# Sending the lags to DRAM later and loading feed-forward weights ahead of the Toeplitz rows, in a post-norm sequence block on one core

**Trace summary.** The page is one execution under the profiler, slowest core; times in us unless marked ns, Lnnn a source line. Parts: engine busy times, 40 slices in busy tenths (PEclk is TensorE's granted clock), DMA queues, the critical chain, the costliest instruction groups (busy, mean ns, idle before and its releaser), DMA issues.

```text
span 178.9 us, 2526 instructions
## 1 busy us (share of the span) xinstructions
PE 165.1 (92%) x790; PEld 133.3 (75%) x790; DVE 125.0 (70%) x258; ACT 99.0 (55%) x163; POOL 79.7 (45%) x88
## 2 busy tenths in 40 slices
PE   6079999899999999999999999999999999999960
PEld 2067758475798887688888888888888888889960
DVE  1024999999999999796353998675369985332651
ACT  0144059901113522954738997486999987773320
POOL 1000669999999899495020542204007640000221
PEclk9999999999999999999999999999999999999998
DMA  4959893201000000000000000010000100000021
GB/s 127 321 143 330 317 406 90 59 0 42 20 0 4 0 0 0 2 0 4 0 2 0 0 0 4 0 59 0 0 4 2 59 2 0 4 0 0 0 91 33
DMA packets 6158, 9.49 MB, mean 53 GB/s; under 512 B 832, under 2 KB 4224, under 8 KB 6144
## 3 DMA queue, kind: packets, MB, share of 16 engines
q1 hardware_dynamic: 5712, 8.86, 14.5%
q10 hardware_dynamic: 432, 0.45, 0.8%
HBM read 8.23 MB, written 1.07 MB: 52 GB/s over the span
## 4 chain that ended last, share of the span: by engine, by line
PE 73%; DVE 9%; POOL 5%; ACT 3%; issue 3%; DMA 3%; ACTq 1%; POOLq 0%; DVEq 0%
PE psum L841 43%; PE psum L801 12%; PE psum L800 6%; POOL xs_b L405 4%; DMA dcol<-in_dd 3%; DVE tok L582 3%; DVE prod_a L597 2%; PE psum L788 2%; PE psum L877 2%; PE psum L768 2%; PE psum L817 1%; DVE prod_b L597 1%; DVE xs_a L597 1%; PE psum L767 1%; PE psum L775 1%
## 5 line engine op out<-in xcount | busy, mean ns | idle before, releaser
L841 PE MATMUL psum<-hidden,wr 128*128 128x512 f32 (+1 forms) x312 | 67.6, 372 | 0.0
L841 PEld LDWEIGHTS psum<-hidden,wr 128*128 128x128 f32 x312 | 54.2, 189 | 9.7
L656 DVE TENSOR_TENSOR hidden<-ring,hidden 128x512 fp32r<-128x512 f32 x36 | 27.0, 764 | 23.3 <-ACT hidden L543 23.3
L523 ACT ACTIVATE ring<-psum,scales 128x512 f32<-128x512 f32 x44 | 29.8, 687 | 18.8 <-PE psum L841 18.4
L543 ACT ACTIVATE hidden<-ring 128x512 fp32r<-128x512 f32 x44 | 26.7, 629 | 2.7 <-DVE ring L650 2.2
L417 POOL TENSOR_TENSOR kv<-tok,k 128x512 f32<-128x512 f32 x16 | 16.7, 1070 | 19.2 <-PE psum L801 16.8
L616 DVE TENSOR_REDUCE y<-qy 128x64 f32<-128x512 f32 x32 | 20.9, 679 | 0.1
L607 DVE TENSOR_TENSOR qy<-psum,tok 128x512 f32<-128x512 f32 x32 | 20.9, 682 | 0.0
L423 POOL TENSOR_TENSOR hidden<-ring,hidden 128x512 fp32r<-128x512 f32 x8 | 11.8, 1485 | 18.7 <-ACT hidden L543 18.7
L801 PE MATMUL psum<-kv,toep 128*128 128x256 f32 x64 | 19.0, 379 | 0.0
L383 POOL TENSOR_SCALAR rstd<-mv 128x4 f32<-128x4 f32 (+1 forms) x9 | 2.5, 274 | 36.3 <-DVE mv L689 29.9
(11 more groups left out here) (92 smaller groups left out, 243.2 us busy)
## 6 DMA issues: line engine op xcount, KB each, us to landing
w<-in_w SPq DMA_DIRECT2D x4, 704.0 KB, 9.5
toep<-lags_out SPq DMA_DIRECT2D x4, 512.0 KB, 5.8
tok<-in_x SPq DMA_DIRECT2D x4, 256.0 KB, 2.8
xT<-in_xT SPq DMA_DIRECT2D x3, 256.0 KB, 6.1
out_x<-tok SPq DMA_DIRECT2D x3, 256.0 KB, 2.0
spec<-in_spec SPq DMA_DIRECT2D x1, 385.0 KB, 5.0
xT<-in_xT SPq DMA_DIRECT2D x2, 128.0 KB, 3.8
out_x<-tok SPq DMA_DIRECT2D x2, 128.0 KB, 2.6
```

What stands on the lines that cost most here:

```text
L523: nc.scalar.activation(ring_of(b), src, func, scale=scale).then_inc(act_ready, 1)
L656: v.tensor_tensor(t[:, 1, b[2], :], ring_of(b), t[:, 0, b[2], :].bitcast(F32), ALU.subtract)\
L841: ins = nc.tensor.matmul(out, wt, xt, start=(i == 0), stop=(i == len(todo) - 1))
```

**Timings so far.**

| | us |
|---|---|
| median of 3 executions | 180.66 |
| lowest, highest | 180.31, 181.46 |
| the profiled execution's own time | 180.65 |
| its span (first to last instruction in the profile) | 178.9 |
| PE busy, share of the span | 165.1, 92% |
| DVE busy | 125.0, 70% |
| ACT busy | 99.0, 55% |
| POOL busy | 79.7, 45% |

**Task.**

```
q, k, v = (einsum('bld,ed->bel', u, W) + b)          # three projections
k  = irfft(rfft(ssm_k_kernel) * rfft(k))[:l] + ssm_k_D[:, None] * k
kv = k (heads, i) * v (heads, j)                     # outer product in each head, 16 heads
y  = irfft(rfft(kv) * rfft(ssm_kernel))[:l] + kv * D
y  = (q * y).sum(axis=1)
x  = layernorm(u + y @ Wo.T + bo)
h  = silu(x @ w1 * s1) * (x @ w2 * s2)               # 128 -> 512
h  = gelu(h @ h1 * s3); h = gelu(h @ h2 * s4)        # 512 -> 512, twice
x  = layernorm(x + h @ w3 * s5)                      # 512 -> 128
```

**Change tried.** ACT no longer waits for `lags_ready` ahead of its list. The write of `lags` to DRAM is issued inside the list, behind the reversal of input piece 2 (`xrev 2`). SP issues the five small arrays and the four segments of `w` right behind the input pieces, and waits for `lags_stored` and issues the four `toep` loads after them. On PE the wait for `back_ready` moves from in front of the first to in front of the second matmul of each `qkv` step. The order of the compute instructions of every engine is the same.

```diff
@@ sync
                 if i == 2:
                     sp.dma_start(idft[:], a["idft"]).then_inc(loaded["idft"], 16)
-
-            sp.wait_ge(lags_stored, 16)
-            for i in range(4):
-                rows = bass.AP(tensor=lags_out, offset=QH * i * (P - 1 + L), ap=[[1, P], [P - 1 + L, QH], [1, L]])
-                sp.dma_start(toep[:, QH * i:QH * (i + 1)], rows).then_inc(loaded[f"toep{i}"], 16)
             for t, name in ((woT, "woT"), (scales, "scales"), (s3, "s3")):
                 sp.dma_start(t[:], a[name]).then_inc(loaded["small"], 16)
             for t, name in ((bo, "bo"), (s3_row, "s3_row")):
@@
             for i in range(SEGS):
                 sp.dma_start(w[:, i * SEG:(i + 1) * SEG], a["w"][:, i * SEG:(i + 1) * SEG])\
                     .then_inc(loaded[f"w{i}"], 16)
+
+            sp.wait_ge(lags_stored, 16)
+            for i in range(4):
+                rows = bass.AP(tensor=lags_out, offset=QH * i * (P - 1 + L), ap=[[1, P], [P - 1 + L, QH], [1, L]])
+                sp.dma_start(toep[:, QH * i:QH * (i + 1)], rows).then_inc(loaded[f"toep{i}"], 16)
             for c in range(CHUNKS):
@@ scalar
             act.dma_start(kd[P - 32:, :], a["kd"]).then_inc(loaded["kd"], 16)
-            act.wait_ge(const_ready, 4)
-            act.wait_ge(lags_ready, 1)
-            act.dma_start(lags_out.ap(), lags[:]).then_inc(lags_stored, 16)
 
             for s in act_steps:
@@ scalar, xrev
                     nc.scalar.activation(xTb[:, lo:hi, :], xT[:, lo:hi, ::-1], ACT.Copy).then_inc(back_ready, 1)
+                    if s[1] == 2:
+                        act.wait_ge(lags_ready, 1)
+                        act.dma_start(lags_out.ap(), lags[:]).then_inc(lags_stored, 16)
@@ tensor, qkv
                     out = into(s)[:, 0:3 * P]
+
+                    nc.tensor.matmul(out[:, 2 * P:], xT[:, t, :], wqkv[:, 2 * P:], start=True, stop=True)
                     pe.wait_ge(back_ready, nth["xrev", piece])
-
-                    nc.tensor.matmul(out[:, 2 * P:], xT[:, t, :], wqkv[:, 2 * P:], start=True, stop=True)
                     nc.tensor.matmul(out[:, 0:2 * P], xTb[:, t, :], wqkv[:, 0:2 * P], start=True, stop=True)\
                         .then_inc(made["qkv"], 1)
```

**Outcome.** Run time went down by 3.1%.

The changed kernel takes 175.21 us in the median of 5 executions, the kernel before beside it 181.15; the ratio is 0.969, with a 95% interval of 0.966 to 0.972 (single executions far above the others, as the one of 177.97 us, are left out of this ratio and of those further down). The forecast was 175.2 us.

What follows compares the result with a forecast made beforehand. The prediction took the moment at which `spec` starts on PE, 14.41 us, as the bound. From 180.65 us it took 5.56 for the earlier start and added 0.1 for a wait at `xbo 1`: 175.2 us, range 174.2 to 177.6.

Steps and rivals of the forecast that it cites:

- The write of the lags leaves the head of ACT: On ACT, the table load runs from 3.03 us, the first reversal from 4.3, PE's first matmul on reversed data about 4.8.
- `kd` is late next: Load on ACT's queue: lands at 8.39 us after 5.8, then holds `kk` and so `spec`, which starts at 8.85.
- the term of 5.56 us: Start of `spec` on PE moves from 14.41 to 8.85 us, a gain of 5.56 (5.16 at the late end).
- The sum: Whole kernel: 180.65 - 5.56 + 0.1 = 175.2 us.
- `xbo 1`: On DVE, due at 25.5 us, residual there at 26.3: a wait of 0 to 1.2 us, taken as 0.1.
- The moved wait of PE costs and gives nothing: Wait between a `qkv` step's two matmuls on PE: costed at 0, up to 0.4 us if PE should bind.
- SP's loads: On SP's queue in the new order, lags land between 11.2 and 14.8 us, `w` by 18.1, Toeplitz rows by 25.1.
- the second rival: The write of the lags waits for all of `w`, landing at 18.1; `xbo 1` waits 2.5 us: 177.6 us, chance 0.08.
- the fourth case: `kd` on ACT's queue starved by SP's full queue, landing at 18.1, `spec` at 18.6: 184.8 us, chance 0.03.
- costs nothing: `w` on SP's queue lands earlier than before and ACT reads it later than `k2 0`: cost nothing.
- a sign that it is wrong: The prediction is wrong if, among other signs, `xbo` or a `head` waits more than 1.2 us for a load.
- The low clock in front of `spec`: PE idles 1.35 us before `spec`, then runs at half rate for 3.0 us, losing 1.5: 176.7 us, chance 0.10.

Runs made afterwards that it cites:

- kd_late_x_on_act: The changed kernel with residuals of chunks 0 and 1 loaded on ACT's queue and `kd` issued last of the early loads, on SP's queue: 177.28 us, ratio 0.975.
- kd_third_x_on_act: The changed kernel with residuals of chunks 0 and 1 loaded on ACT's queue and `kd` issued third there, behind `wqkv` and `bqkv`: 174.70 us, ratio 0.967.
- pe_wait_old_x_on_act: The changed kernel with residuals of chunks 0 and 1 on ACT's queue and PE's wait again before both `qkv` matmuls: 175.07 us, ratio 0.966.
- sp_old_order: The changed kernel with SP's loads back in the old order, `toep` ahead of the small arrays and `w`: 179.84 us, ratio 0.994.
- x1_behind_wtest: The changed kernel with chunk 0's residual loaded on ACT's queue and chunk 1's by SP behind PE's `wtest`, late on purpose: 179.81 us, ratio 0.995.
- x1_late_on_act: The changed kernel with residuals of chunks 0 and 1 on ACT's queue, chunk 1's placed behind `wsum 3` instead of `wsum 0`: 175.23 us, ratio 0.966.

**Why the prediction was right.**

- *The write of the lags leaves the head of ACT.* Right. The table load came at 3.06 (3.03 forecast), the first reversal at 4.36 (4.3), and PE's first matmul on reversed data at 4.87 (4.8).
- *`kd` is late next.* Right: a later `kd` made the kernel slower (kd_late_x_on_act), and with an earlier one `spec` started at 7.76 (the profile of kd_third_x_on_act). It landed at 8.7 (8.39), since it took 6.1 us, not 5.8; `spec` came at 9.10 (8.85, with 9.25 as the late end), so the term of 5.56 us measured 5.31 at `spec` and 5.2 from the products on. In the executions of 177.97 and 180.19 us `spec` came at 8.72 and 8.89 and the products 5.58 and 5.41 us earlier than before, so the term is of the right size and moves by some 0.4 us with the execution. There PE's `qkv` steps ended only just before `kk` did: PE stood for 0.18 us in front of `spec` in the one and for none that shows in the other, so `kd` and PE bind almost together.
- *The sum.* That it meets the median to 0.01 us is partly luck. In the execution of 175.19 us the start gave 0.35 us less than forecast, the wait at `xbo 1` that was put at 0.1 was 0, and 0.3 us of the spans' difference lie behind the last compute instruction, where the prediction had nothing.
- *The moved wait of PE costs and gives nothing.* Right by pe_wait_old_x_on_act.
- *SP's loads.* The lags landed at 8.59 + 5.8 = 14.4, inside 11.2 to 14.8 (in the two late executions it was outside, at 14.9 and 15.5), while `w` was still being moved, so ACT's queue was served beside SP's full one and the second rival did not come. `kd` was not starved, as the fourth case had it. That `w` being earlier "costs nothing" was right but too small a statement: sp_old_order shows that with `w` late the gain of the start is lost.
- *`xbo 1`.* Here the working was off. The estimate by adding all transfers had the residual at 26.3 and a wait of 0 to 1.2 us; it was 0 in the execution of 175.19, but 1.78 and 3.05 in two others. Both are over the 1.2 us that the prediction had named as a sign that it is wrong, so in these executions this part of it failed; the median doesn't show it, since by their times most executions are without the wait. And a wait there costs more than itself, which the prediction had put down only for the gap in front of `spec`: in x1_behind_wtest the low clock behind PE's idle time came on top.
- *The low clock in front of `spec`.* PE stood 1.61 us there, longer than the 1.35 forecast, since its `qkv` steps were quick from 4.87 on; the next matmuls still took 0.39 us a pair, as before the change (0.38). With 1.89 us of idle time in kd_late_x_on_act they took 0.64; what decides between the two no run here shows. The argument that without a gap in front of them the first `qkv` steps would escape the lower clock does not hold in every execution: in that of 177.97 us they came right behind the warm-ups, at 4.59, and the first pair was as slow as before (1.06 us).

**What to carry to other kernels.**

A small write that waits at the head of an engine's program holds everything behind it; before moving it, look for the load that will be late next, and for each queue that it is moved past. Such a change can hang on two edits that are each worth little or nothing by themselves (ratios 0.994 and 0.999 here): the new start was only kept because the loads that the now earlier work reads were reordered with it. A load that lands just in time in one execution can be late in another, and here, where TensorE waited for it, the lower clock behind the gap added to the wait.

**What the runs showed of the hardware that was not expected.**

- A DMA that stands behind a compute instruction in ACT's program does not wait for it: the lags were issued at 8.59, as the reversal ahead of them began (8.58), and in x1_late_on_act a load was issued 3.9 us before the instruction in front of it started.
- The first `qkv` matmuls ran at the full rate in the execution of 175.19 (0.65 us for the first pair of L768, where a single one took 0.63 before), but not in that of 177.97, although both start at 4.59, right behind the warm-ups. The rows of the latter:

```profile
4.59 0.63 PE L766 MATMUL psum<-wqkv,xT 128*128 128x128 f32 x2
5.01 1.06 PE L768 MATMUL psum<-wqkv,xTb 128*128 128x256 f32 x2
...
8.72 0.49 PE L754 MATMUL psum<-spec 128*128 128x128 f32 x2 [0.18 <-DVE spec L575]
```

- The order of two early loads on one queue changed more than their sizes suggest, in the profiled executions: with 16 KB of `kd` ahead of `bqkv`, DVE's first copy waited for `bqkv` until 8.1 us; with `kd` behind it, `spec` could start at 7.8.
- The same 256 KB load, on the same queue behind the same loads, took 4.9 us to land in one execution, 6.8 in another and 8.1 in a third.
